# Six weight pieces' low parts and one table field on GpSimd in a vision block with routed experts

## The chip, the cores and the metric

The kernel runs on one core of a Trainium2 chip. The metric is the time of one execution on the device in microseconds (us). The core has TensorE for matrix products, VectorE (DVE in the profile), ScalarE (ACT) and GpSimd (POOL) for elementwise work, and SyncE (SP), whose queue starts most DMAs. Every engine works through its own list of instructions in order; semaphores tie the lists together. Tiles live in SBUF, products land in PSUM.

## What is computed

The reference is one block of a vision transformer for 64 images. Patches are embedded and two class tokens put in front, which makes 38 tokens of 256 features per image, 2432 in all. Then comes attention with 8 heads, and then a feed-forward layer of one shared expert and seven routed ones. The part that the change touches is the last:

```python
def _expert(h, g, u, d):
    return jnp.einsum('...i,hi->...h', jax.nn.silu(h @ g.T) * (h @ u.T), d)
shared_out = _expert(x, sg, su, sd)
probs = jax.nn.softmax(x @ wr.T + rb, axis=-1)
scores, idx = jax.lax.top_k(probs, TOP_K)
scores = scores / scores.sum(axis=-1, keepdims=True)
w = jnp.sum(scores[..., None] * jax.nn.one_hot(idx, E_ROUTED, dtype=x.dtype), axis=-2)
out = shared_out
for e in range(E_ROUTED):
    out = out + w[..., e:e + 1] * _expert(x, rg[e], ru[e], rd[e])
```

Hidden width is 704, two experts of seven are chosen for each token.

## The kernel before

**Numbers in two parts.** Most matrix products are made from fp16 pairs: a number is scaled, rounded to fp16 (the high part), and what rounding lost is rounded again (the low part). Three products of parts replace one in fp32.

**Weight pieces.** The weights of the 8 experts come as 24 pieces of 128 x 1536 fp32 (three for each expert; pieces 0 to 2 are the shared one's). For each piece `n` there are three stages. `load_piece` (lines 428 to 433, SP) brings it into one of the two buffers `w_stage[:, n % 2]`; from piece 2 on it first waits until the low part of piece n - 2 is done. `high_piece` (lines 702 to 713, ScalarE) writes 64 times the piece as fp16 into `w[:, n, 0]`. `low_piece` (lines 954 to 957, VectorE) reads the buffer and the high part and writes the low part into `w[:, n, 1]`:

```python
nc.vector.scalar_tensor_tensor(out=w[:, n, 1], in0=w_stage[:, n % 2], scalar=W_SCALE, in1=w[:, n, 0],
                               op0=ALU.mult, op1=ALU.subtract).then_inc(piece_ready, 1)
```

TensorE waits for all 24 low parts (line 1440) before the routed experts.

**The shared expert** works on 19 tiles of 128 tokens: gates and ups on TensorE, silu on ScalarE, the product on VectorE (`product_a`, line 905; `product_b`, line 918), a high half on ScalarE and a low half (`low_hidden`) on GpSimd for tiles 0 to 12 (line 509) and on VectorE from tile 13 on (line 932), the down product on TensorE (`shared_down`, line 1307), and the result with its residual on VectorE (`shared_results`, line 945). The product of tile 13 waits for the low halves of tile 12.

**The last steps of attention** for a tile of tokens: the sum with the residual on GpSimd (`add_attention`, line 505), statistics on VectorE (`stats4`, line 889), a power on GpSimd (`power`, line 469), the layer norm on ScalarE (`norm4`, line 663), a transpose and the router's product on TensorE (lines 1256 and 1265).

**Routing.** When all tiles' logits are there, VectorE chooses two experts for each token (`choose`, line 979; `finish_routing`, line 989; `split_weights`, line 1023; `growth` is an exponential that ScalarE makes for it, line 715). A table tells each slot of the routed experts which token it holds and with what weight. It is a sum of matrix products over 38 picks, in four chunks. VectorE makes for a chunk the one-hot lanes and five fields of 50 columns for each pick (`hots`, line 1033): field 0 is a comparison, field 1 is field 0 times the token's number, field 2 is field 0 times a part of the weight. GpSimd makes fields 3 and 4 (`low_weight_fields`, line 518) and TensorE adds the chunk up (`fill_table`, line 1348). `read_table` (line 1056, VectorE) turns the sum into indices, and GpSimd's indirect DMAs (`gather`, line 528) fetch the tokens of the first slot tile.

**The routed experts** then run over 25 slot tiles of 256 slots as a pipeline on all engines (line 1444 for TensorE).

**The order** up to the routed experts is written by keys. Each family of stages has a due time for its member n, and each stage an offset to it; `in_order` (line 99) sorts an engine's stages by the sum. Due times are those of `tile_key`, `group_key`, `shared_key` and `piece_key` (lines 77 to 96):

```python
def shared_key(t):
    return 12.525 + 0.8897 * t if t < SHARED_BESIDE else 24.068 + 0.5399 * (t - SHARED_BESIDE)
```

So piece 11 is due at 23.440 and tile 12 of the shared expert at 23.201; ScalarE's high part of a piece has the offset 0.187, VectorE's low part 0.204, GpSimd's low halves of a hidden tile 0.361 and 0.464. The first gather has the key 26.834. SP's loads lie in one list with its stores, sorted in the same way.

Of the kernel before, what the change touches and what calls it, by code (L numbers as in the profile page):

```python
# [16 lines left out]
ACT = mybir.ActivationFunctionType  # L17
X = mybir.AxisListType.X

P = 128  # L20
# [9 lines left out]
TILES = ROWS // P  # L30
# [13 lines left out]
ROUTED, TOP = 7, 2  # L44
# [3 lines left out]
PIECES = 3 * EXPERTS  # L48
# [4 lines left out]
HALF_TILES = SLOT_TILES * SLOT_HALVES  # L53
PICKS = TOP * TILES
CHUNKS = 4
# [3 lines left out]
MIDDLE = ROWS // 2  # L59
W_STEP = 4096.0  # L60

NEVER = -3e38
TAKEN = -1e30

# [8 lines left out]
W_SCALE = 64.0  # L73
# [15 lines left out]
def piece_key(n):  # L89
    if n < 3:  # L90
        return 2.0 + n
    if n < 10:
        return 19.798 + 0.4441 * (n - 3)
    if n < 20:
        return 23.052 + 0.3878 * (n - 10)
    return (26.845, 27.480, 29.018, 31.467)[n - 20]


def in_order(*families):
# [66 lines left out]
def program(nc, a, out):  # L166
# [101 lines left out]
    def sem(name):  # L268
        return ctx.enter_context(nc.semaphore(name))

    def sems(*names):
        return (sem(name) for name in names)
# [16 lines left out]
    aggr3, eps3, root3, shift3, xn0_ready, xT_made, xT_hi, xT_ready, v_made, v_ready = sems(  # L289
        "aggr3", "eps3", "root3", "shift3", "xn0_ready", "xT_made", "xT_hi", "xT_ready", "v_made", "v_ready")  # L290
    piece_loaded, vbd_loaded, o_stored = both("piece_loaded"), both("vbd_loaded"), both("o_stored")
    piece_hi, piece_ready = sems("piece_hi", "piece_ready")
    proj_made, proj_even, proj_odd, score_made, most_ready, centred, exp_ready, total_ready, share_ready, prob_ready = sems(
        "proj_made", "proj_even", "proj_odd", "score_made", "most_ready", "centred", "exp_ready", "total_ready",
        "share_ready", "prob_ready")
# [58 lines left out]
    def _(sp):  # L354
# [73 lines left out]
        def load_piece(n):  # L428
            if n < 2:
                sp.wait_ge(m_qk_ready, 1)  # L430
            else:
                sp.wait_ge(piece_ready, n - 1)
            sp.dma_start(w_stage[:, n % 2], a["pieces"][n]).then_inc(piece_loaded[n % 2], 16)

        def load_shared_residual(t):
# [24 lines left out]
    def _(pool):  # L460
# [48 lines left out]
        def low_hidden(half):  # L509
# [5 lines left out]
                                            ALU.subtract).then_inc(shT_early, 1)  # L515
            return stage

        def low_weight_fields(c):
            pool.wait_ge(hots_made, c + 1)
            picks = range(CHUNK * c, min(CHUNK * c + CHUNK, PICKS))  # L520
            for field in (3, 4):
                last = nc.gpsimd.tensor_tensor(
                    fields[:, c % 2, 0:len(picks), field], fields[:, c % 2, 0:len(picks), 0],
                    part[:, field - 1, picks[0]:picks[-1] + 1].unsqueeze(2).to_broadcast([P, len(picks), HALF_TILES]),
                    ALU.mult)
            last.then_inc(low_fields, 1)

        def gather(t):
# [6 lines left out]
            for half in range(SLOT_HALVES):  # L535
# [10 lines left out]
                 (TILES, shared_key, [(0.361, low_hidden(0)), (0.464, low_hidden(1))]),  # L546
                 once(-0.500, widen_shift), once(2.958, zero_values), once(2.237, zero_slack),
                 once(2.735, zero_products),
                 (CHUNKS, lambda c: 26.5 + 0.3 * c, [(-2.412, low_weight_fields)]),
                 once(26.834, lambda: gather(FIRST_ROUTED)))  # L550

        def add_results(t):
# [24 lines left out]
    def _(act):  # L577
# [124 lines left out]
        def high_piece(n):  # L702
            act.wait_ge(piece_loaded[n % 2], 16 * (n // 2 + 1))
            if n == 3:
                for stored, count in stored_counts(v_stored, TILES) + stored_counts(h0_stored, TILES):
                    act.wait_ge(stored, count)
            if n == 10:
                for pair in range(2):
                    act.wait_ge(o_stored[pair], 16 * GROUPS)
            if n >= 20:  # L710
                covered = -(-((n + 1) * PIECE_BYTES - (PIECES * PIECE_BYTES - TILES * shared_tile_bytes)) // shared_tile_bytes)
                act.wait_ge(sgu_made, 2 * min(covered, TILES))
            nc.scalar.activation(w[:, n, 0], w_stage[:, n % 2], ACT.Copy, scale=W_SCALE).then_inc(piece_hi, 1)  # L713

        def grow():
            act.wait_ge(gap_ready, 1)
# [62 lines left out]
    def _(dve):  # L779
# [172 lines left out]
                                           op0=ALU.mult, op1=ALU.add).then_inc(sy_ready, 1)  # L952

        def low_piece(n):
            dve.wait_ge(piece_hi, n + 1)
            nc.vector.scalar_tensor_tensor(out=w[:, n, 1], in0=w_stage[:, n % 2], scalar=W_SCALE, in1=w[:, n, 0],  # L956
                                           op0=ALU.mult, op1=ALU.subtract).then_inc(piece_ready, 1)

        steps = [0]

# [72 lines left out]
        def hots(c):  # L1033
            if c == 0:
                dve.wait_ge(parts_made, 1)
            if c >= 2:
                dve.wait_ge(table_filled, c - 1)
            picks = slice(CHUNK * c, min(CHUNK * c + CHUNK, PICKS))
            n = picks.stop - picks.start
# [2 lines left out]
            next_step(nc.vector.tensor_tensor(  # L1042
                fields[:, c % 2, 0:n, 0], half_tiles[:].unsqueeze(1).to_broadcast([P, n, HALF_TILES]),
                half_tile[:, picks].unsqueeze(2).to_broadcast([P, n, HALF_TILES]), ALU.is_equal))
            for choice in range(TOP):
                lo, hi = max(picks.start, TILES * choice), min(picks.stop, TILES * choice + TILES)
                if lo < hi:
                    nc.vector.tensor_tensor(
                        fields[:, c % 2, lo - picks.start:hi - picks.start, 1], fields[:, c % 2, lo - picks.start:hi - picks.start, 0],
                        centred_ids[:, lo - TILES * choice:hi - TILES * choice].unsqueeze(2)  # L1050
                        .to_broadcast([P, hi - lo, HALF_TILES]), ALU.mult)
            nc.vector.tensor_tensor(fields[:, c % 2, 0:n, 2], fields[:, c % 2, 0:n, 0],
                                    part[:, 1, picks].unsqueeze(2).to_broadcast([P, n, HALF_TILES]), ALU.mult
                                    ).then_inc(hots_made, 1)
# [78 lines left out]
    def _(pe):  # L1133
# [303 lines left out]
                    last.then_inc(down_made, 1)  # L1437
            return stage

        pe.wait_ge(piece_ready, PIECES)  # L1440
        ends += [nc.values_load(bounds[0:1, e:e + 1], engines=[pe.engine], min_val=0, max_val=SLOT_TILES,
                                skip_runtime_bounds_check_because="they are sums of tile counts")
                 for e in range(ROUTED - 1)]
# [6 lines left out]
def laid_out(i):  # L1450
# [45 lines left out]
    router[..., :ROUTED] = f("L0_ffn_wr").T.reshape(DIM_BLOCKS, P, ROUTED).transpose(1, 0, 2)  # L1496
    router_bias = np.full(EXPERTS, NEVER, np.float32)
    router_bias[:ROUTED] = f("L0_ffn_rb")
# [36 lines left out]
```

## Time and profile before

| | us |
|---|---|
| median of 3 runs | 786.78 (786.17 to 787.5) |
| the profiled execution | 786.46 |
| its span, first to last instruction | 784.6 |
| TensorE busy | 698.2 (89%) |
| VectorE busy | 431.8 (55%) |
| ScalarE busy | 360.5 (46%) |
| GpSimd busy | 295.8 (38%) |

The profile is one execution of the program. A row of a timeline has the start and the length of an instruction (or of several alike, with their count), the engine, the line of the kernel, the operation, and the tile written and those read; in brackets stands how long the engine was idle before it and what ended that. PE is TensorE, PEld its loading of weights. A row of the stretches gives the busy time of each engine between two moments, with the number of instructions, and the mean granted clock of TensorE as a share of full speed.

### The profile page before, as it was taken

What the parts mean: (1) busy time and instruction counts of PE and PEld (TensorE: products, weight loads), DVE (VectorE), ACT (ScalarE), POOL (GpSimd) and SP (SyncE); (2) the same over time, 40 slices, a digit from 0 to 9 for tenths busy, and PEclk for the clock granted to TensorE, in tenths of its full rate; (3) what the DMA queues carried; (4) which work ended last, traced back from release to release, by engine and by line L of the source; (5) the groups of instructions that cost most, each with busy time, mean ns of one, the idle gap of its engine ahead of it and who ended that gap; (6) DMA issues with size and microseconds to landing.
All of it is one profiled execution on the core that took longest, in us unless ns stands there. A gap on an engine that the chain in (4) does not pass through costs nothing.

```text
span 784.6 us, 20010 instructions
## 1 busy us (share of the span) xinstructions
PE 698.2 (89%) x7380; PEld 604.3 (77%) x7380; DVE 431.8 (55%) x955; ACT 360.5 (46%) x665; POOL 295.8 (38%) x377
## 2 busy tenths in 40 slices
PE   3588999999999999998786728999999999999992
PEld 3367888889988989897675616888888888888881
DVE  4577656766655655475588962444444444444441
ACT  3345445446655555574644322444444444444441
POOL 2343333334333432343411440534534534534522
PEclk9689979989999999997897858999999999999996
DMA  5354323333333222246663260323223223313322
GB/s 193 115 141 134 104 76 85 109 87 98 87 87 92 78 71 78 85 142 185 209 204 108 94 187 1 48 36 54 46 35 53 46 34 53 44 37 53 42 28 26
DMA packets 62405, 68.36 MB, mean 87 GB/s; under 512 B 26084, under 2 KB 54796, under 8 KB 62196
## 3 DMA queue, kind: packets, MB, share of 16 engines
q1 hardware_dynamic: 52740, 54.34, 23.2%
q0 software_dynamic: 9600, 13.11, 10.7%
q8 instruction: 45, 0.74, 0.4%
q14 instruction: 20, 0.16, 0.1%
HBM read 45.94 MB, written 21.76 MB: 86 GB/s over the span
## 4 chain that ended last, share of the span: by engine, by line
PE 79%; DVE 10%; ACT 3%; issue 3%; DMA 2%; POOL 2%; SPq 0%; DVEq 0%; ACTq 0%
PE banks L1406 23%; PE banks L1425 10%; PE banks L1279 8%; PE banks L1232 7%; PE banks L1214 6%; PE banks L1166 6%; PE banks L1248 5%; PE banks L1321 4%; PE banks L1432 2%; PE banks L1156 2%; DVE expert_w L956 1%; PE banks L1193 1%; PE banks L1367 1%; DVE prob L879 1%; DVE most L877 1%
## 5 line engine op out<-in xcount | busy, mean ns | idle before, releaser
L1406 PE MATMUL banks<-xh,expert_w 128*128 128x256 f16 x1650 | 194.8, 275 | 10.3 <-issue 10.3
L1406 PEld LDWEIGHTS banks<-xh,expert_w 128*128 x1650 | 160.6, 99 | 32.5 <-issue 10.7
L561 POOL DMA_INDIRECT out<-yo,add_at x50 | 79.8, 1595 | 171.2 <-ACT yo L761 163.6
L1279 PE MATMUL banks<-xTs,expert_w 128*128 128x128 f16 x1254 | 88.5, 233 | 15.3 <-DVE prod_a L915 12.7
L734 ACT ACTIVATE silu<-banks 128x512 f32<-128x512 f32 x75 | 44.8, 597 | 113.2 <-PE banks L1406 113.2
L1425 PE MATMUL banks<-expert_w,hT 128*128 x750 | 94.2, 273 | 2.3 <-DVE hT L1107 2.0
L1279 PEld LDWEIGHTS banks<-xTs,expert_w 128*128 128x128 f16 x1254 | 80.9, 105 | 18.7 <-issue 17.0
L1085 DVE SCALAR_TENSOR_TENSOR prod<-banks,silu 128x512 f32<-128x512 f32 x50 | 34.6, 692 | 91.4 <-ACT silu L734 91.4
L1425 PEld LDWEIGHTS banks<-expert_w,hT 128*128 128x128 f16 x750 | 73.2, 98 | 11.4 <-issue 2.9
L1214 PE MATMUL banks<-xnT,mqk 128*128 128x152 f16 x768 | 65.4, 241 | 6.5 <-DVE prob L879 4.2
L472 POOL TENSOR_TENSOR sd<-mv,pow_consts 128x1 f32<-128x1 f32 x76 | 22.3, 294 | 129.6 <-DVE mv L814 46.6
L1214 PEld LDWEIGHTS banks<-xnT,mqk 128*128 128x128 f16 x768 | 56.8, 104 | 11.3 <-issue 8.8
L1232 PEld LDWEIGHTS banks<-q,k 64*64 64x64 f32 x1024 | 57.7, 138 | 6.2 <-issue 4.6
L1232 PE MATMUL banks<-q,k 64*64 64x38 f32 x1024 | 61.6, 228 | 0.8 <-ACT k L644 0.7
L537 POOL DMA_INDIRECT xg<-xn_d,gather_at x50 | 51.9, 1038 | 18.0 <-issue 11.3
L1166 PE MATMUL banks<-wtok,zT 128*128 128x256 f16 x342 | 49.6, 309 | 5.3 <-DVE zT L827 5.3
L1102 DVE TENSOR_TENSOR hT<-prod,hT 128x512 f16<-128x512 f32 x50 | 34.6, 692 | 35.6 <-ACT hT L744 35.6
L744 ACT ACTIVATE hT<-prod 128x512 f16<-128x512 f32 x50 | 31.5, 630 | 40.6 <-DVE prod L1085 40.6
L956 DVE SCALAR_TENSOR_TENSOR expert_w<-w_stage,expert_w 128x1536 f16<-128x1536 f32 x24 | 43.9, 1828 | 10.2 <-ACT expert_w L713 10.0
L1166 PEld LDWEIGHTS banks<-wtok,zT 128*128 128x128 f16 x342 | 36.5, 110 | 14.5 <-DVE zT L827 6.6
L1248 PE MATMUL banks<-vbd,prob 128*38 128x64 f32 x512 | 46.8, 244 | 0.4 <-issue 0.3
L1248 PEld LDWEIGHTS banks<-vbd,prob 128*38 128x38 f32 x512 | 41.3, 168 | 6.4 <-issue 4.2
(183 smaller groups left out, 1076.6 us busy)
## 6 DMA issues: line engine op xcount, KB each, us to landing
w_stage<-in_pieces SPq DMA_DIRECT2D x24, 768.0 KB, 4.6
pix<-in_patches SPq DMA_DIRECT2D x19, 384.0 KB, 4.4
h_d<-h SPq DMA_DIRECT2D x19, 128.0 KB, 3.8
v_d<-v SPq DMA_DIRECT2D x19, 128.0 KB, 2.0
vbd<-v_d SPq DMA_DIRECT2D x64, 38.0 KB
attn_d<-ob SPq DMA_DIRECT2D x32, 76.0 KB
h1t<-h_d SPq DMA_DIRECT2D x19, 128.0 KB, 2.9
attn_t<-attn_d SPq DMA_DIRECT2D x19, 128.0 KB, 2.9
```

What stands on the lines that cost most here:

```text
L537: pool.indirect_dma_start(xg[:, t.slot, half], None, xn_d[:], bass.IndirectOffsetOnAxis(ap=gather_at[:, at:at + 1], axis=0)).then_inc(xg_l ...
L561: pool.indirect_dma_start(out[:], bass.IndirectOffsetOnAxis(ap=add_at[:, SLOT_HALVES * t.k + half:SLOT_HALVES * t.k + half + 1], axis=0), ...
L734: nc.scalar.activation(silu[:, s], banks[:, 1 + s], ACT.Silu, scale=1 / W_SCALE).then_inc(silu_ready, 1)
L956: nc.vector.scalar_tensor_tensor(out=w[:, n, 1], in0=w_stage[:, n % 2], scalar=W_SCALE, in1=w[:, n, 0], op0=ALU.mult, op1=ALU.subtract).th ...
L1085: last = nc.vector.scalar_tensor_tensor(out=prod[:, s], in0=banks[:, 3 + s], scalar=H_SCALE / W_SCALE, in1=silu[:, s], op0=ALU.mult, op1=A ...
L1166: last = nc.tensor.matmul(banks[:, ZT, 0:DIM], zT[:, t % 2, zp, P * b:P * b + P], wtok[:, wp, b], start=b == 0 and (zp, wp) == (0, 0), sto ...
L1214: last = nc.tensor.matmul(banks[:, PROJ + pair, GROUP * n:GROUP * n + GROUP], mqk[:, mp, d, at:at + P], xnT[:, xp, d, g * GROUP:g * GROUP ...
L1232: last = nc.tensor.matmul(banks[KEY * b:KEY * b + KEY, PROJ + pair, TOKENS * h:TOKENS * h + TOKENS], k64[:, g % 2, at:at + KEY], q64[:, g ...
L1248: last = nc.tensor.matmul(banks[0:TOKENS, MIXED, 2 * VAL * h:2 * VAL * h + 2 * VAL], prob[:, g % 2, pair, h:IMAGE64:HEADS], vbd[:, g % 2, ...
L1279: last = nc.tensor.matmul(banks[:, bank, at:at + P], w[:, d, wp, cols:cols + P], xTs[:, t, xp, d], start=d == 0 and (wp, xp) == (0, 0), st ...
L1406: last = nc.tensor.matmul(banks[:, bank, ROUTED_TILE * block:ROUTED_TILE * block + ROUTED_TILE], pieces(d, wp, slice(cols + P * block, col ...
L1425: nc.tensor.matmul(banks[:, 5 + half, 0:DIM], hT[:, t.slot, hp, block, P * half:P * half + P], pieces(2, wp, slice(DIM * block, DIM * bloc ...
```

## The change

GpSimd takes over the low parts of pieces 8, 11, 14, 17, 20 and 22, and the multiplication for field 1 in all four chunks. For each of the six pieces ScalarE, right behind the high part, multiplies the buffer by 64 in place, so that GpSimd has a plain subtraction; a semaphore of its own (`piece_ready_pool`) counts these low parts, and SP and TensorE wait for both counts. On GpSimd the low parts have the offset 0.1 to the piece's due time, and `low_weight_fields` the offset -1.0 instead of -2.412.

```diff
+POOL_PIECES = (8, 11, 14, 17, 20, 22)
+def low_by(pieces_before):
+    by_pool = sum(n < pieces_before for n in POOL_PIECES)
+    return pieces_before - by_pool, by_pool
@@ load_piece (SP)
-                sp.wait_ge(piece_ready, n - 1)
+                for ready, count in zip((piece_ready, piece_ready_pool), low_by(n - 1)):
+                    if count:
+                        sp.wait_ge(ready, count)
@@ GpSimd
+        def low_piece(n):
+            if n in POOL_PIECES:
+                pool.wait_ge(piece_scaled, POOL_PIECES.index(n) + 1)
+                nc.gpsimd.tensor_tensor(w[:, n, 1], w_stage[:, n % 2], w[:, n, 0], ALU.subtract
+                                        ).then_inc(piece_ready_pool, 1)
@@ low_weight_fields (GpSimd)
+            for choice in range(TOP):
+                lo, hi = max(picks.start, TILES * choice), min(picks.stop, TILES * choice + TILES)
+                if lo < hi:
+                    nc.gpsimd.tensor_tensor(
+                        fields[:, c % 2, lo - picks.start:hi - picks.start, 1], fields[:, c % 2, lo - picks.start:hi - picks.start, 0],
+                        centred_ids[:, lo - TILES * choice:hi - TILES * choice].unsqueeze(2)
+                        .to_broadcast([P, hi - lo, HALF_TILES]), ALU.mult)
@@ order of GpSimd
-                 (CHUNKS, lambda c: 26.5 + 0.3 * c, [(-2.412, low_weight_fields)]),
+                 (CHUNKS, lambda c: 26.5 + 0.3 * c, [(-1.0, low_weight_fields)]),
+                 (PIECES, piece_key, [(0.1, low_piece)]),
@@ high_piece (ScalarE)
+            if n in POOL_PIECES:
+                nc.scalar.activation(w_stage[:, n % 2], w_stage[:, n % 2], ACT.Copy, scale=W_SCALE
+                                     ).then_inc(piece_scaled, 1)
@@ low_piece (VectorE)
+            if n not in POOL_PIECES:
...
@@ hots (VectorE): the five multiplications for field 1 are taken out
...
@@ TensorE, ahead of the routed experts
-        pe.wait_ge(piece_ready, PIECES)
+        for ready, count in zip((piece_ready, piece_ready_pool), low_by(PIECES)):
+            pe.wait_ge(ready, count)
```

## Rows read from the trace of the kernel before

**Rows 1.** The page: the span, and the loads of pieces.

```profile
span 784.6 us, 20010 instructions
...
w_stage<-in_pieces SPq DMA_DIRECT2D x24, 768.0 KB, 4.6
```

**Rows 2.** Busy time by stretch: PE, PEld, DVE, ACT, POOL, then granted clock, DMA share, GB/s.

```profile
419.00:457.00 38.00, 26.42 (x249) 21.99 (x250) 36.47 (x68) 14.84 (x23) 13.90 (x10) 0.77 0.35 108
457.00:473.00 16.00, 2.95 (x13) 1.55 (x10) 6.26 (x6) 3.96 (x4) 6.61 (x7) 0.50 0.53 156
```

**Rows 3.** Groups by line: busy us, mean ns of one, then idle us before.

```profile
L713 ACT ACTIVATE expert_w<-w_stage 128x1536 f16<-128x1536 f32 x24 | 35.4, 1475 | 10.2 <-DMA w_stage<-in_pieces 10.2
...
L497 POOL TENSOR_TENSOR y<-y,g_row 128x256 f32<-128x256 f32 x19 | 13.8, 726 | 28.8 <-ACT y L619 28.8
...
L1040 DVE TENSOR_TENSOR lane_hot<-lanes,lane 128x1280 f16<-128x1280 f32 (+1 forms) x4 | 6.0, 1488 | 0.1
...
L1048 DVE TENSOR_TENSOR fields<-fields,centred_ids 128x500 f16<-128x500 f16 (+3 forms) x5 | 2.7, 552 | 0.1
```

**Rows 4.** Timelines of VectorE and GpSimd at pieces 3 and 18.

```profile
335.37 1.76 DVE L956 SCALAR_TENSOR_TENSOR expert_w<-w_stage,expert_w 128x1536 f16<-128x1536 f32 x1 [0.49 <-ACT expert_w L713]
...
335.74 1.91 POOL L514 TENSOR_TENSOR hTs<-prod_b,hTs 128x256 f16<-128x256 f32 x1
...
440.58 3.90 POOL L522 TENSOR_TENSOR fields<-fields,part 128x500 f16<-128x500 f16 x2 [3.64 <-DVE fields L1052]
...
441.02 2.58 DVE L956 SCALAR_TENSOR_TENSOR expert_w<-w_stage,expert_w 128x1536 f16<-128x1536 f32 x1
```

**Rows 5.** Timelines of all engines, 380 to 393 us, around hidden tile 12.

```profile
380.96 0.72 POOL L507 TENSOR_TENSOR h1t<-h1t,attn_t 128x256 f32<-128x256 f32 x1 [1.64 <-DMA attn_t<-attn_d]
...
386.27 1.16 POOL L514 TENSOR_TENSOR hTs<-prod_a,hTs 128x512 f16<-128x512 f32 x1 [1.43 <-ACT hTs L696]
387.62 0.67 POOL L514 TENSOR_TENSOR hTs<-prod_b,hTs 128x256 f16<-128x256 f32 x1 [0.19 <-ACT hTs L696]
...
387.44 1.47 ACT L713 ACTIVATE expert_w<-w_stage 128x1536 f16<-128x1536 f32 x1
...
390.45 1.80 PE L1321 MATMUL banks<-expert_w,hTs 128*128 128x256 f16 x15
...
392.71 0.42 DVE L950 SCALAR_TENSOR_TENSOR yos<-banks,res 128x256 f32<-128x256 f32 x1 [1.28 <-PE banks L1326]
```

**Rows 6.** Busy time in the stretch behind TensorE's gap at 431.

```profile
435.90:440.50 4.60, 4.60 (x35) 3.99 (x36) 4.52 (x7) 0.51 (x1) 1.04 (x2) 0.52 0.63 199
```

**Rows 7.** Timeline of TensorE in that stretch, with a down product.

```profile
435.90 2.72 PE L1279 MATMUL banks<-xTs,expert_w 128*128 128x128 f16 x24 [4.50 <-DVE prod_a L915]
438.41 2.42 PE L1321 MATMUL banks<-expert_w,hTs 128*128 128x256 f16 x12
```

**Rows 8.** Timelines of ScalarE and VectorE, piece 14 and the choice of experts.

```profile
399.98 1.48 ACT L713 ACTIVATE expert_w<-w_stage 128x1536 f16<-128x1536 f32 x1 [0.21 <-DMA w_stage<-in_pieces]
...
405.75 0.28 DVE L940 TENSOR_TENSOR hTs<-prod_b,hTs 128x128 f16<-128x128 f32 x1
...
406.37 0.31 DVE L973 TENSOR_REDUCE best<-logit 128x19 f32<-128x152 f32 x1
...
413.91 0.18 DVE L991 TENSOR_SCALAR gap<-growth 128x19 f32<-128x19 f32 x1 [0.70 <-ACT growth L718]
```

**Rows 9.** Timelines of VectorE and GpSimd, from the table to the last piece.

```profile
451.81 0.20 DVE L1059 COPY pads<-banks 128x50 f32<-128x50 f32 x1
...
453.81 0.19 DVE L1070 TENSOR_SCALAR slot_weight<-pads 128x50 f32<-128x50 f32 x1
...
454.76 1.74 DVE L956 SCALAR_TENSOR_TENSOR expert_w<-w_stage,expert_w 128x1536 f16<-128x1536 f32 x1
...
455.83 1.51 POOL L537 DMA_INDIRECT xg<-xn_d,gather_at  x1 [0.30 <-issue]
...
468.18 1.76 DVE L956 SCALAR_TENSOR_TENSOR expert_w<-w_stage,expert_w 128x1536 f16<-128x1536 f32 x1 [3.84 <-ACT expert_w L713]
```

More of the change, by code:

```diff
@@ L291, in program @@
     piece_loaded, vbd_loaded, o_stored = both("piece_loaded"), both("vbd_loaded"), both("o_stored")
-    piece_hi, piece_ready = sems("piece_hi", "piece_ready")
+    piece_hi, piece_ready, piece_ready_pool, piece_scaled = sems("piece_hi", "piece_ready", "piece_ready_pool", "piece_scaled")
     proj_made, proj_even, proj_odd, score_made, most_ready, centred, exp_ready, total_ready, share_ready, prob_ready = sems(
@@ L954, in low_piece @@
         def low_piece(n):
-            dve.wait_ge(piece_hi, n + 1)
-            nc.vector.scalar_tensor_tensor(out=w[:, n, 1], in0=w_stage[:, n % 2], scalar=W_SCALE, in1=w[:, n, 0],
-                                           op0=ALU.mult, op1=ALU.subtract).then_inc(piece_ready, 1)
+            if n not in POOL_PIECES:
+                dve.wait_ge(piece_hi, n + 1)
+                nc.vector.scalar_tensor_tensor(out=w[:, n, 1], in0=w_stage[:, n % 2], scalar=W_SCALE, in1=w[:, n, 0],
+                                               op0=ALU.mult, op1=ALU.subtract).then_inc(piece_ready, 1)
         steps = [0]
@@ L1044, in hots @@
                 half_tile[:, picks].unsqueeze(2).to_broadcast([P, n, HALF_TILES]), ALU.is_equal))
[L1045 to L1051, printed above, removed]
             nc.vector.tensor_tensor(fields[:, c % 2, 0:n, 2], fields[:, c % 2, 0:n, 0],
```

## The prediction

> **What bounds the kernel now.** I read the page first, then the busy time by stretch, then the timelines of the engines that the change touches. The profiled execution takes 786.46 us, its span 784.6 [rows 1]; the 1.9 around it I leave alone, and the median of the runs (786.78) is 0.3 above, so I make the sum against 786.46 and add 0.3. From about 473 us to the end TensorE runs the routed experts without gaps, and nothing in that part is edited. The edit lies in the passage before it, 368 to 470 us. There VectorE is the full engine: 36.47 of the 38 us from 419 to 457 busy, TensorE only 26.42 and at a granted clock of 0.77; from 457 to 473 TensorE has 2.95 us of work [rows 2] and everything waits for the last weight pieces. So relief for VectorE could pay, if it reaches the table and the last piece.
>
> **Prices.** A low part on VectorE takes 1.75 us where nothing holds it up (335.37 [rows 4]), a high part on ScalarE 1.475, the multiplication for field 1 0.55 on average over five [rows 3]. VectorE loses six low parts (10.5) and 2.8 of field 1. ScalarE gains six scalings of the same size as a high part: 1.475 each. No row has GpSimd subtracting 1536 columns. The nearest are the same operation on the same types (fp32 minus fp16 to fp16): 1.16 us for 512 columns, 0.67 for 256 [rows 5]. The line through both gives 0.18 + 1536 x 0.00191 = 3.1 us, which I take. Ends: 1.75 (as fast as VectorE) and 4.4 (the 726 ns for 256 columns [rows 3], times six). The GPSIMD Engine Reference of the Trainium skill, section "Elementwise — side-by-side cycle accounting", speaks against the change: it has 4497 ns for a two-input operation on 2048 columns, about half VectorE's rate. That is an estimate of 3.4 us here, and over the five pieces that count below it would make my sum 1.3 us longer.
>
> **The port.** The price alone says too little, as the two engines keep each other out. VectorE's low part runs from 335.37 to 337.13; GpSimd's subtraction of 256 columns, begun at 335.74, takes 1.91 instead of 0.67. The other way, VectorE's low part of piece 18 takes 2.58 instead of 1.75 beside GpSimd's two field multiplications, and these 3.90 [rows 4]: 3.90 less 1.75 and a little waiting is about 0.9 each. So an instruction of VectorE with both inputs in SBUF and one of GpSimd exclude each other for their whole length, and take turns when both have a queue. A 3.1 us hold on GpSimd can cost VectorE more than the 1.75 it saved. VectorE's reads of PSUM (products, results) go on beside it.
>
> **Piece 8** is covered: ScalarE is free for the scaling, and the second layer norm of tile 16 comes about 1 us later, which GpSimd's wait for the next attention rows (1.64 us, to 380.96 [rows 5]) swallows. Its price without that cover is this 1 us. SP's next load leaves about 1 us later too, but VectorE's turn for that piece comes only after those rows.
>
> **Piece 11 is put at a bad place.** By the keys its low part (23.540) stands on GpSimd in front of hidden tile 12's low parts (23.562, 23.665) and the sum for tile 18; but ScalarE has its high part behind tile 12's own high halves. That begins at 387.44 [rows 5]; high part and scaling end at 390.4, GpSimd's low part at 393.5. The hidden tile's first low part, at 386.27 before, comes at 393.5 and ends at 394.7. TensorE's shared down product of tile 12 (18 matmuls from 390.45) needs it: 394.7 - 390.45 = **+4.2 us**. Behind it wait VectorE's shared result (392.71 before), and in VectorE's order the statistics of tile 18, the last router row and the routing. In the 38 us of [rows 2] VectorE has only 1.5 us of gaps to take a delay up in, so it is carried on.
>
> **TensorE's clock.** A gap of this size is followed by half speed: from 435.9 the granted clock is 0.52 for 4.6 us (the 1.2 GHz level) [rows 6], behind a gap of 4.50 us, and 12 matmuls of a down product take 2.42 us there, 202 ns each [rows 7], against 1.80 for 15 [rows 5], 120 ns. For 18 that is 18 x 0.082 = **+1.5**; ends 0 and 1.5. From here I count in times of before, with 5.7 added to all.
>
> **Piece 14.** High part 399.98 to 401.46, scaling to 402.9, GpSimd 402.9 to 406.0. The products of tiles 14 and 15 run beside it, but the two short subtractions ahead of choosing the experts (0.62 together) must wait to 406.0. Choosing starts at 406.6 instead of 406.37 [rows 8]: **+0.2**, where 1.75 was saved. Then the gates come early and the 0.70 wait for the growth [rows 8] goes, **-0.6** net.
>
> **The table.** Chunk 0's field 1 saves VectorE 0.6, but its next instruction (chunk 1's lanes, 1.4 us) then waits for three multiplications on GpSimd instead of two, and ends where it did, 431.4. Chunk 1 without field 1 and without piece 17 brings the end of tile 17's product forward by 0.6 + 1.75 = 2.4, to 433.3. From here both engines queue for the port. GpSimd has chunk 1's four multiplications (field 1 falls in two parts there), then piece 17, then chunks 2 and 3 with three each; VectorE has two short subtractions, chunk 2's lanes, field 0 and field 2 (1.4, 0.6, 0.6, by [rows 3]), a hidden low part and piece 18. In turns: chunk 2's lanes 435.3 to 436.7, the fourth multiplication to 437.6, field 0 to 438.2, **piece 17 to 441.3**, field 2 to 441.9, hidden part to 442.6, a multiplication to 443.5, piece 18 to 445.2. It ended at 443.60 [rows 4]: 1.6 late. Chunk 3's three multiplications then take turns with two short subtractions and piece 19, and are done at 454.0; TensorE's last table products (1.0) end at 455.1, where reading the table began at 451.81 [rows 9]: **+3.3**, the -0.4 of the paragraph above included.
>
> **The last pieces.** The table was read at 454.0, and the first gather held GpSimd to 457.34 [rows 9]. In GpSimd's order piece 20's low part stands behind that gather; on VectorE it ended at 456.5, ahead of it. From table read: gather 3.3, piece 20's low part 3.1, load of piece 22 4.6 [rows 1], high part and scaling 2.9, low part of piece 22 3.1: 17.0. Beside the latter VectorE must do piece 23, whose load was freed by piece 21 (held up by 20's low part) and whose high part comes behind 22's scaling; kept out by the port, it ends 1.75 later: 18.8. Before, 454.0 to the end of piece 23 (468.18 + 1.76) [rows 9] was 15.9: **+2.9**. The later gathers behind piece 22 on GpSimd have some 8 us until TensorE wants them, and cost nothing.
>
> **The sum:** 4.2 + 1.5 + 3.3 + 2.9 = 11.9; 786.46 + 11.9 + 0.3 = 798.7. Five holds count (11, 14, 17, 20, 22). At 1.75 each the sum loses 1.35 x 5 = 6.8 (791.9); at 4.4 it gains 6.5 (805).
>
> **Rivals.** (a) The wait at piece 11 is swallowed, because waits for DMAs and ScalarE around it cover it. For: GpSimd's own gaps of 1.64 and 1.43 us. Against: the tile's result waits for TensorE [rows 5], not for a DMA. Without 4.2 + 1.5: 793.0. (b) The port holds only instructions as short as those seen, and 3.1 us of GpSimd runs beside VectorE. Then VectorE saves 1.75 + 1.75 + 2.4 = 5.9 before the table, and the tail is 17.0 against 15.9: 5.7 - 5.9 + 1.1 = 0.9, 787.7. Against: both directions in [rows 4]. (c) Faster: VectorE alone sets the pace from 397. Its relief decides if it meets the table with the port free and piece 11's delay is not inherited, that is if the shared result of tile 12 still starts near 392.71: -5.9 + 1.1 = -4.8, 782.0. For it speaks 36.47 of 38; against it the order on GpSimd. (d) That the edit does not do what it says is excluded by the code: the six low parts leave VectorE's list.
>
> **How the numbers follow.** My forecast 0.73, (a) 0.14, (b) 0.08, (c) 0.05. The range takes in (a) and the bounds of the GpSimd price nearly to their ends: 791.0 to 803.5, 0.83 of it inside by these cases. A measurement tells 0.2%, 1.6 us, from no change: faster 0.05, same 0.06 (of (b)), slower 0.89.
>
> **What would show it.** In the profile after: 18 low parts on VectorE, six of about 3.1 us on GpSimd; hidden tile 12's first low part after 393 and TensorE's gap of 4 us ahead of its down product, at half clock behind it; choosing the experts some 5.9 later; VectorE instructions of 3 to 4 us around piece 17; piece 20's low part after the first gather; routed experts from about 485. If tile 12's down product still starts near 390.5, piece 11's step is wrong; if VectorE's two-input instructions keep their length beside a low part on GpSimd, the port step is.

## The result, and the profile of the changed kernel

Over 20 runs of each the changed kernel takes 792.47 us (788.22 to 797.69), the kernel before 783.74 (778.44 to 787.5). The ratio on record is 1.0121 [1.009, 1.0151]; times 783.74 that is +9.5 us (7.1 to 11.8), where the two medians differ by 8.7. Slower was forecast, by 11.9. The three runs known ahead of the prediction (786.78) lie 3 us above the median of the 20, so it is the difference that is compared from here on, not the time.

The page of the changed kernel, to be held against [rows 1]. Its profiled execution takes 791.78 us.

```profile
span 790.0 us, 20031 instructions
```

Spans of single executions are a poor ruler here. ScalarE's high part of piece 8, ahead of which nothing is edited, begins at 368.56 in the execution of before, at 365.23 in this one, and between 360.5 and 369.1 over the ten profiles of this study. These differences go with TensorE's granted clock between 100 and 200 us: it is 0.98 in the three executions in which piece 8 begins at 360.5 to 361.8, and 0.91 to 0.93 in the seven others, with TensorE busy for 95.6 us in all of them. Busy time in that stretch (PE, PEld, DVE, ACT, POOL, then granted clock, DMA share, GB/s), of the kernel before and of the one in which piece 11 stands later:

```profile
100.00:200.00 100.00, 95.58 (x1152) 84.14 (x1149) 63.65 (x180) 51.27 (x102) 36.10 (x71) 0.91 0.33 92
...
100.00:200.00 100.00, 95.58 (x1227) 84.23 (x1225) 67.72 (x190) 54.08 (x106) 37.70 (x75) 0.98 0.37 102
```

So each stretch is measured from there, between instructions that every kernel has. This table is worked out from the starts in the timelines (the "last low part" is its end). "Before" has two executions of the same kernel.

```text
us                                                    before   before, again   after
piece 8's high part  -> piece 11's high part           18.88       18.50       18.44
piece 11's high part -> shared result of tile 12        5.27        5.42       11.06
shared result        -> choosing the experts           13.66       13.65       13.85
choosing             -> reading the table              45.44       45.44       46.35
reading the table    -> last low part                  18.13       16.91       20.45
last low part        -> first routed matmul             3.10        3.19        3.19
sum                                                   104.48      103.11      113.34
first routed matmul  -> end of the span               311.56      310.29      311.43
```

The passage is 8.9 to 10.2 us longer, which answers to the 9.5 of the runs. Behind it no loss is to be seen (the last row), and ahead of it nothing is edited. Three stretches hold it: around piece 11, the table, the tail. Without any edit in them these stretches vary too: the one around piece 11 from 5.25 to 6.22 over six executions, the table from 45.44 to 45.64 over four, the tail from 16.4 to 18.2 over five. Piece 8 costs nothing that shows in the first row.

**Piece 11.** Timelines of the changed kernel around hidden tile 12 (start, length, engine, line, operation, idle time before with what ended it): GpSimd, TensorE, VectorE. They answer to [rows 5]. The first row is ScalarE's.

```profile
381.80 0.61 ACT L720 ACTIVATE hTs<-prod_a 128x512 f16<-128x512 f32 x1
...
386.58 3.10 POOL L531 TENSOR_TENSOR expert_w<-w_stage,expert_w 128x1536 f16<-128x1536 f32 x1 [5.52 <-ACT w_stage L739]
389.63 1.16 POOL L524 TENSOR_TENSOR hTs<-prod_a,hTs 128x512 f16<-128x512 f32 x1
...
390.84 3.38 PE L1342 MATMUL banks<-expert_w,hTs 128*128 128x256 f16 x15 [3.05 <-POOL hTs L524]
394.16 0.53 PE L1347 MATMUL banks<-expert_w,hTs 64*128 64x256 f16 x3
...
394.73 0.42 DVE L977 SCALAR_TENSOR_TENSOR yos<-banks,res 128x256 f32<-128x256 f32 x1 [2.49 <-PE banks L1347]
```

The reader is to see GpSimd idle for 5.52 us, standing before the wait for ScalarE's scaling (line 739), while the 512 columns of the hidden tile, whose high half is there at 382.41, come behind that wait, at 389.63. TensorE waits for them. Its 18 matmuls then last from 390.84 to 394.69, 3.85 us, where 2.26 were enough before (390.45 to the start of VectorE's result, 392.71, in [rows 5]).

Busy time by stretch, of the changed kernel: these matmuls but the last few, choosing to reading the table, and the tail.

```profile
390.84:394.00 3.16, 3.16 (x15) 2.11 (x15) 0.69 (x1) 0.63 (x1) 1.26 (x2) 0.50 0.77 271
408.58:454.93 46.35, 30.43 (x335) 25.87 (x332) 43.72 (x83) 17.90 (x27) 22.00 (x14) 0.82 0.36 112
454.93:478.57 23.64, 4.06 (x21) 2.58 (x22) 10.21 (x20) 7.71 (x8) 12.62 (x9) 0.59 0.39 132
```

The same of the kernel before: these matmuls, and choosing to reading the table.

```profile
390.45:392.70 2.25, 2.25 (x27) 1.66 (x23) 0.98 (x3) 1.16 (x2) 0.84 (x1) 1.00 0.54 54
406.37:451.81 45.44, 32.74 (x357) 27.99 (x354) 42.35 (x90) 16.90 (x26) 11.51 (x8) 0.78 0.34 109
```

Behind the gap the granted clock is 0.50, the lower level of 1.2 GHz, where it was 1.00 before. And from choosing to the table VectorE is busy 43.72 us of 46.35, against 42.35 of 45.44 before, although the five multiplications for field 1 (2.8 [rows 3]) and the low part of piece 17 (1.75) have left it: its other instructions have grown by some 6 us in all (43.72 - 42.35 + 2.8 + 1.75). The rows below show them longer where GpSimd reads beside them; the prediction's name for that is the port.

**Piece 14.** Timelines of the changed kernel, GpSimd and VectorE, ahead of choosing the experts ([rows 8]).

```profile
405.00 3.10 POOL L531 TENSOR_TENSOR expert_w<-w_stage,expert_w 128x1536 f16<-128x1536 f32 x1 [6.61 <-ACT w_stage L739]
...
406.67 1.58 DVE L967 TENSOR_TENSOR hTs<-prod_b,hTs 128x128 f16<-128x128 f32 x1
...
408.58 0.31 DVE L1001 TENSOR_REDUCE best<-logit 128x19 f32<-128x152 f32 x1
```

A subtraction of 128 columns that took 0.28 before [rows 8] lasts 1.58: it ends 0.15 us behind GpSimd's low part, and choosing the experts stands behind it.

**The table.** Timelines of VectorE and GpSimd in the changed kernel, chunks 1 and 2 of the table and the end of chunk 3. They answer to [rows 4].

```profile
429.52 1.48 DVE L1068 TENSOR_TENSOR lane_hot<-lanes,lane 128x1280 f16<-128x1280 f32 x1
...
429.61 3.70 POOL L545 TENSOR_TENSOR fields<-fields,part 128x500 f16<-128x500 f16 x2
...
430.92 1.50 DVE L1070 TENSOR_TENSOR fields<-half_tiles,half_tile 128x500 f16<-128x500 f32 x1
432.46 1.39 DVE L1073 TENSOR_TENSOR fields<-fields,part 128x500 f16<-128x500 f16 x1
...
438.39 3.53 POOL L531 TENSOR_TENSOR expert_w<-w_stage,expert_w 128x1536 f16<-128x1536 f32 x1
...
438.99 3.46 DVE L1073 TENSOR_TENSOR fields<-fields,part 128x500 f16<-128x500 f16 x1
...
450.49 3.24 POOL L545 TENSOR_TENSOR fields<-fields,part 128x400 f16<-128x400 f16 x2
...
452.93 1.34 DVE L964 TENSOR_TENSOR hTs<-prod_a,hTs 128x512 f16<-128x512 f32 x1
454.93 0.21 DVE L1080 COPY pads<-banks 128x50 f32<-128x50 f32 x1 [0.66 <-PE banks L1375]
```

Piece 17's low part keeps field 2 of chunk 2 for 3.46 us, as the walk of the prediction had it. The first two lines are what it did not have: VectorE's lanes of chunk 1 run at their full speed from 429.52, ahead of the second and third multiplication of GpSimd, which wait (3.70 for two). In the last rows GpSimd's multiplications for chunk 3 end at 453.73, the last hidden half on VectorE takes 1.34, and reading then waits 0.66 for TensorE. In the kernel before that half took 0.68, and the reading began right behind it (451.81 [rows 9]):

```profile
451.20 0.68 DVE L937 TENSOR_TENSOR hTs<-prod_a,hTs 128x512 f16<-128x512 f32 x1
```

**The tail.** Timelines of GpSimd, ScalarE, VectorE and TensorE in the changed kernel, the last pieces ([rows 9]).

```profile
458.97 1.02 POOL L560 DMA_INDIRECT xg<-xn_d,gather_at  x1 [0.30 <-issue]
460.01 3.10 POOL L531 TENSOR_TENSOR expert_w<-w_stage,expert_w 128x1536 f16<-128x1536 f32 x1
...
470.67 3.10 POOL L531 TENSOR_TENSOR expert_w<-w_stage,expert_w 128x1536 f16<-128x1536 f32 x1 [7.56 <-ACT w_stage L739]
...
472.82 2.56 DVE L984 SCALAR_TENSOR_TENSOR expert_w<-w_stage,expert_w 128x1536 f16<-128x1536 f32 x1 [8.08 <-ACT expert_w L737]
478.57 5.59 PE L1427 MATMUL banks<-xh,expert_w 128*128 128x256 f16 x30 [15.54 <-issue]
```

Piece 20's low part stands behind the first gather and ends at 463.11, where on VectorE it ended at 456.5 [rows 9]; piece 22's load can only follow it (ScalarE starts on it 4.6 later), and beside 22's low part on GpSimd the last one on VectorE takes 2.56, 0.8 more than its 1.75.

### The profile page after: what moved, and what is told of

Its sections match the earlier page's. It is cut to its first block, busy times and chain, and to the rows that moved or that the text cites. A ratio compares the mean times of both kernels' runs of the same rounds, so it can differ in the third digit from the quotient of the medians.

```text
span 790.0 us, 20031 instructions
## 1 busy us (share of the span) xinstructions
PE 690.4 (87%) x7380; PEld 598.3 (76%) x7380; DVE 428.9 (54%) x944; ACT 368.3 (47%) x671; POOL 320.5 (41%) x388
## 4 chain that ended last, share of the span: by engine, by line
PE 77%; DVE 8%; issue 3%; POOL 3%; DMA 3%; ACT 3%; SPq 1%; DVEq 0%; ACTq 0%; POOLq 0%
PE banks L1427 23%; PE banks L1446 10%; PE banks L1253 7%; PE banks L1300 6%; PE banks L1235 6%; PE banks L1187 6%; PE banks L1269 5%; PE banks L1342 3%; PE banks L1453 2%; PE banks L1177 2%; PE banks L1388 1%; PE banks L1214 1%; DVE expert_w L984 1%; DMA vbd<-v_d 1%; POOL fields L545 1%
## 5 line engine op out<-in xcount | busy, mean ns | idle before, releaser
L1427 PEld LDWEIGHTS banks<-xh,expert_w 128*128 x1650 | 160.5, 99 | 37.7 <-issue 15.9
L1300 PE MATMUL banks<-xTs,expert_w 128*128 128x128 f16 x1254 | 86.8, 230 | 11.8 <-DVE prod_a L942 8.7
L1446 PEld LDWEIGHTS banks<-expert_w,hT 128*128 128x128 f16 x750 | 73.2, 98 | 11.4 <-issue 2.9
L482 POOL TENSOR_TENSOR sd<-mv,pow_consts 128x1 f32<-128x1 f32 x76 | 22.4, 295 | 128.1 <-DVE mv L841 45.1
L1235 PE MATMUL banks<-xnT,mqk 128*128 128x152 f16 x768 | 63.6, 237 | 6.2 <-DVE prob L906 3.6
L1235 PEld LDWEIGHTS banks<-xnT,mqk 128*128 128x128 f16 x768 | 55.0, 102 | 10.8 <-issue 8.3
L560 POOL DMA_INDIRECT xg<-xn_d,gather_at x50 | 50.3, 1005 | 15.2 <-issue 11.5
L485 POOL TENSOR_TENSOR r<-sd,pow_consts 128x1 f32<-128x1 f32 x76 | 43.8, 577 | 5.9
```

The lines of the kernel that those rows point to most:

```text
L485: nc.gpsimd.tensor_tensor(root[:, t % 2], shifted[:, t % 2], pow_consts[:, 0:1], ALU.pow).then_inc(done, 1)
L560: pool.indirect_dma_start(xg[:, t.slot, half], None, xn_d[:], bass.IndirectOffsetOnAxis(ap=gather_at[:, at:at + 1], axis=0)).then_inc(xg_l ...
L1235: last = nc.tensor.matmul(banks[:, PROJ + pair, GROUP * n:GROUP * n + GROUP], mqk[:, mp, d, at:at + P], xnT[:, xp, d, g * GROUP:g * GROUP ...
L1300: last = nc.tensor.matmul(banks[:, bank, at:at + P], w[:, d, wp, cols:cols + P], xTs[:, t, xp, d], start=d == 0 and (wp, xp) == (0, 0), st ...
L1427: last = nc.tensor.matmul(banks[:, bank, ROUTED_TILE * block:ROUTED_TILE * block + ROUTED_TILE], pieces(d, wp, slice(cols + P * block, col ...
L1446: nc.tensor.matmul(banks[:, 5 + half, 0:DIM], hT[:, t.slot, hp, block, P * half:P * half + P], pieces(2, wp, slice(DIM * block, DIM * bloc ...
```

## The experiments

Seven edited kernels, and the kernel before once more. The theory was that three places cost the time (piece 11's place in GpSimd's order, the table's queue for the port, the tail behind the first gather), each as the prediction says. The rivals: that the port alone makes the loss, and that what is lost at one place is swallowed at the next. Ratios are to the kernel before, run on the same chip. In the profiles I read the same stretches as above.

### Piece 11 behind the hidden tile

All of the change, but piece 11's low part stands on GpSimd behind tile 12's two low halves.

```diff
-                 (PIECES, piece_key, [(0.1, low_piece)]),
+                 (PIECES, lambda n: 23.6 if n == 11 else piece_key(n), [(0.1, low_piece)]),
```

> The changed kernel with piece 11's low part behind hidden tile 12's two low halves on GpSimd (key 23.70 instead of 23.54), all else as changed. Theory (the place on GpSimd costs 4.2 us of waiting and 1.5 us of half clock): the down product of tile 12 starts as in the kernel before, about 3 us after piece 11's high part begins instead of 7; tile 18's residual sum is still some 1 us late. 4.6 us less than the changed kernel: +0.6% against the kernel before, where the change itself has +1.2%. Rival (the wait is swallowed by other waits): no gain, still +1.2%.

Measured: 1.0101 [1.0061, 1.0141]. The expected +0.6% lies at the lower end of the interval, the rival's +1.2% well inside it: the ratio does not tell the kernel from the change itself. The profile does: from piece 11's high part to the result of tile 12 it has 5.20 us, as before (5.27), so the whole 5.8 of that stretch come from this one place in the order. But the next stretch, to choosing the experts, is 15.40 instead of 13.85. GpSimd, VectorE and TensorE in this kernel, and in the last two rows TensorE in the kernel before:

```profile
382.25 3.11 POOL L531 TENSOR_TENSOR expert_w<-w_stage,expert_w 128x1536 f16<-128x1536 f32 x1 [2.08 <-ACT w_stage L739]
385.31 0.73 POOL L517 TENSOR_TENSOR h1t<-h1t,attn_t 128x256 f32<-128x256 f32 x1
...
384.53 0.42 DVE L977 SCALAR_TENSOR_TENSOR yos<-banks,res 128x256 f32<-128x256 f32 x1 [1.10 <-PE banks L1347]
...
390.29 0.44 PE L1283 MATMUL banks<-ident,xn 128*128 128x128 f32 x2 [2.00 <-ACT xn L692]
390.97 2.60 PE L1300 MATMUL banks<-xTs,expert_w 128*128 128x128 f16 x24 [0.25 <-DVE prod_a L942]
...
397.26 0.44 PE L1262 MATMUL banks<-ident,xn 128*128 128x128 f32 x2 [0.79 <-ACT xn L668]
397.95 1.50 PE L1279 MATMUL banks<-xTs,expert_w 128*128 128x128 f16 x24 [0.25 <-DVE prod_a L915]
```

The low part now holds up the sum of tile 18, which begins 0.78 behind the shared result, where before it began 2.3 ahead of it. TensorE waits 2.00 for that tile's normalized rows instead of 0.79, and its next 24 matmuls take 2.60 instead of 1.50, at a granted clock of 0.53 instead of 1.00. So the whole passage is 109.44: 3.9 of the 5.8 are regained, where 4.6 were expected. A later place moves part of the wait to the next user of GpSimd.

### Piece 11 alone

Field 1 is back on VectorE, and only piece 11 goes to GpSimd.

```diff
-POOL_PIECES = (8, 11, 14, 17, 20, 22)
+POOL_PIECES = (11,)
...
-                 (CHUNKS, lambda c: 26.5 + 0.3 * c, [(-1.0, low_weight_fields)]),
+                 (CHUNKS, lambda c: 26.5 + 0.3 * c, [(-2.412, low_weight_fields)]),
...
```

> The kernel before with piece 11's low part alone moved to GpSimd at the changed kernel's place (field 1 and the other pieces stay on VectorE). Theory: the 5.7 us from piece 11's high part to tile 12's shared result arise by this piece alone and are carried to the end: +5.7 us, +0.7%. Rival (swallowed later): within 1 us, +0.1%.

Measured: 1.0066 [1.0038, 1.0095], +5.2 us; +0.7% was expected, and the rival's +0.1% is outside. The stretch to tile 12's result is 11.34, the others are as before (13.65, 45.64, 16.67). TensorE in this kernel:

```profile
387.28 3.38 PE L1342 MATMUL banks<-expert_w,hTs 128*128 128x256 f16 x15 [4.12 <-POOL hTs L524]
```

One low part taken off VectorE, the full engine of this passage, costs 5.2 us, because of what stands behind it on GpSimd. The gap and the slow matmuls are there without any other part of the change.

### Field 1 with pieces 14 and 17

Field 1 stays on GpSimd; pieces 8, 11, 20 and 22 are back on VectorE.

```diff
-POOL_PIECES = (8, 11, 14, 17, 20, 22)
+POOL_PIECES = (14, 17)
```

> The kernel before with field 1 and the low parts of pieces 14 and 17 alone moved to GpSimd. The prediction's walk of the port has the table read 3.3 us later, +0.4%. By the trace of the changed kernel (piece 14 +0.2, the wait for growth -0.8, the rest some +1.7) it is about 1.1 us, +0.15%. If VectorE's relief counted and the port did not: -5 us, -0.6%.

Measured: 1.0045 [1.0016, 1.0074], +3.5 us. The interval goes from +1.3 to +5.8 us: the walk's 3.3 lies in its middle, the other theory's 1.1 just below it. The profile stands between the two: choosing to reading the table is 47.27, +1.8, piece 14 costs its 0.2 (13.84), and the stretch of piece 11, where this kernel has no edit, has 0.8 to 0.95 more. That stretch is 6.06 in the last kernel of this study too, without an edit there. The whole passage is 105.32, 0.8 to 2.2 longer than before. VectorE in this kernel:

```profile
434.23 3.46 DVE L1073 TENSOR_TENSOR fields<-fields,part 128x500 f16<-128x500 f16 x1
...
450.81 0.21 DVE L1080 COPY pads<-banks 128x50 f32<-128x50 f32 x1 [1.31 <-PE banks L1375]
```

Field 2 is held for the same 3.46; the wait for TensorE's last table products is 1.31 here and 0.66 in the changed kernel, which is most of the difference between +1.8 and +0.9.

### Field 1 alone

All low parts are back on VectorE.

```diff
-POOL_PIECES = (8, 11, 14, 17, 20, 22)
+POOL_PIECES = ()
...
```

> The kernel before with field 1's multiplications alone moved to GpSimd; all low parts stay on VectorE. VectorE loses 2.7 us of instructions and GpSimd holds the port some 4 us more. By turns at the port: the table is read within 1 us of before, 0% +-0.15%. If VectorE's relief counted: 2.4 us earlier, -0.3%.

Measured: 1.0026 [0.9987, 1.0065]; choosing to reading the table 46.14, +0.7. The whole passage is 106.59, but 1.1 to 1.4 of what it has more than before stand ahead of piece 11's high part, where nothing is edited. The interval holds both no change and the whole of the table's loss, so this run does not tell these two apart; a gain of more than 0.13%, and with it the rival's -0.3%, is excluded. The multiplications that left VectorE did not pay. VectorE in this kernel, ahead of reading the table:

```profile
448.82 1.33 DVE L963 TENSOR_TENSOR hTs<-prod_a,hTs 128x512 f16<-128x512 f32 x1
450.82 0.21 DVE L1079 COPY pads<-banks 128x50 f32<-128x50 f32 x1 [0.66 <-PE banks L1374]
```

The long last half and the wait of 0.66 are those of the changed kernel, with no low part on GpSimd.

### Pieces 20 and 22 alone

Field 1 and the other four pieces are back on VectorE.

```diff
-POOL_PIECES = (8, 11, 14, 17, 20, 22)
+POOL_PIECES = (20, 22)
...
-                 (CHUNKS, lambda c: 26.5 + 0.3 * c, [(-1.0, low_weight_fields)]),
+                 (CHUNKS, lambda c: 26.5 + 0.3 * c, [(-2.412, low_weight_fields)]),
...
```

> The kernel before with the low parts of pieces 20 and 22 alone moved to GpSimd. Theory (piece 20 waits behind the first gather, ScalarE scales piece 22 on the path, piece 23 is kept out by the port): from reading the table to the last low part 20.5 us instead of 18.1, +2.3 to +2.9 us, +0.3 to 0.4%. Rival (the last load decides and hides it): no difference.

Measured: 1.0057 [1.0027, 1.0086], +4.5 us (2.1 to 6.7); the expected 2.3 to 2.9 lie in the lower part of the interval. From reading the table to the last low part 20.25, where the five executions with an unedited tail have 16.4 to 18.2; all earlier stretches are as before. GpSimd and VectorE in this kernel:

```profile
449.96 3.10 POOL L531 TENSOR_TENSOR expert_w<-w_stage,expert_w 128x1536 f16<-128x1536 f32 x1
...
460.45 3.09 POOL L531 TENSOR_TENSOR expert_w<-w_stage,expert_w 128x1536 f16<-128x1536 f32 x1 [7.40 <-ACT w_stage L732]
...
462.25 2.90 DVE L977 SCALAR_TENSOR_TENSOR expert_w<-w_stage,expert_w 128x1536 f16<-128x1536 f32 x1 [7.57 <-ACT expert_w L730]
```

It is the picture of the changed kernel: piece 20's low part behind the first gather (which ends at 449.93), then load, scaling, low part, and VectorE's last one held 1.15 us. The tail's loss needs nothing of the table's.

### GpSimd writes and does not read

All of the change, but each of the six low parts on GpSimd is two fills with zeros of the same 1536 columns, one behind the other. The low parts of these six pieces are left out of the computation.

```diff
-                nc.gpsimd.tensor_tensor(w[:, n, 1], w_stage[:, n % 2], w[:, n, 0], ALU.subtract
-                                        ).then_inc(piece_ready_pool, 1)
+                nc.gpsimd.memset(w[:, n, 1], 0.0).then_inc(piece_filled, 1)
+                pool.wait_ge(piece_filled, POOL_PIECES.index(n) + 1)
+                nc.gpsimd.memset(w[:, n, 1], 0.0).then_inc(piece_ready_pool, 1)
...
```

> The changed kernel, but on GpSimd each of the six low parts is two fills of its target with zero, one after the other, after the same wait. The six subtractions are left out: these low parts are zero. A fill reads nothing from SBUF. Theory (the port keeps out an instruction of VectorE with two inputs in SBUF only while GpSimd reads there): the waits of VectorE at pieces 14 (1.3 us), 17 (2.8) and 20, 22 (1.6 each, piece 21's and 23's low parts) are gone, while piece 11's place stays; from piece 8's high part to TensorE's start some 4 us less than in the changed kernel, +0.7% against the kernel before. Rival (GpSimd holds VectorE whatever it does, or VectorE was late for other reasons): the same lengths on VectorE as in the changed kernel, +1.2%.

Measured: 1.0033 [0.9997, 1.0068]; the expected +0.7% lies just above the interval. Of the 9.5 us some 7 are gone by the runs, 4.8 by the profiles (108.52 against 113.34). GpSimd and VectorE in this kernel, at pieces 14, 17 and 23:

```profile
408.90 1.38 POOL L531 MEMSET expert_w<- 128x1536 f16 x1 [6.58 <-ACT w_stage L740]
410.33 1.38 POOL L533 MEMSET expert_w<- 128x1536 f16 x1
410.60 0.28 DVE L968 TENSOR_TENSOR hTs<-prod_b,hTs 128x128 f16<-128x128 f32 x1
...
441.94 0.68 DVE L1074 TENSOR_TENSOR fields<-fields,part 128x500 f16<-128x500 f16 x1
...
472.25 1.76 DVE L985 SCALAR_TENSOR_TENSOR expert_w<-w_stage,expert_w 128x1536 f16<-128x1536 f32 x1 [8.48 <-ACT expert_w L738]
```

The two fills hold GpSimd 2.81 us, nearly as long as the subtraction (3.10), and VectorE's instructions beside them keep their length: 0.28 where 1.58 stood, 0.68 where 3.46 stood, 1.76 where 2.56 stood. So it is GpSimd's reading, and not its being busy, that made them long. The Trainium skill, "SBUF — State Buffer", section "Who interferes with whom", says that a VectorE instruction with two inputs in SBUF contends with a GpSimd instruction that reads SBUF, and not with one that only writes it; these rows agree. Piece 11's stretch stays at 11.05, so its price is one of order and not of the port. Without that reading the relief of VectorE does show: 12.55 from the shared result to choosing (13.65 before) and 43.89 from choosing to the table (45.44), 2.65 together.

### The kernel before, once more

No edit; for the spread of one kernel between executions.

> The kernel before once more, for a second profile of it: which of the lengths between piece 8 and TensorE's start of the routed experts vary by themselves. Theory: what lies ahead of piece 8 varies by several us, the lengths behind it by 1 us or so, except that the last loads take 4.5 to 5.7 us.

Measured: 784.3 us. Its stretches stand in the first table: those of the passage agree with the other execution to 0.4 us, but for the tail, 16.91 against 18.13. In the first one it is 5.67 us from the last load's issue (460.99) to ScalarE's high part (466.66), where a load usually lands in 4.6 [rows 1]. The prediction's 15.9 for the tail of before was taken from that execution, and was long by about a microsecond.

### The late pieces ahead of the table, all on VectorE

The kernel before with the same work on the same engines; only the places of pieces 18 to 23 in the orders of VectorE, ScalarE and SP are earlier, ahead of parts of the table.

```diff
+LOW_AT = {18: 26.20, 19: 26.30, 20: 26.54, 21: 27.02, 22: 27.30}
+HIGH_AT = {19: 26.43, 20: 26.50, 21: 27.05, 22: 27.10}
+LOAD_AT = {23: 27.20}
...
-                 (PIECES, piece_key, [(0.187, high_piece)]),
+                 (PIECES, lambda n: HIGH_AT.get(n, piece_key(n) + 0.187), [(0.0, high_piece)]),
...
-                 (PIECES, piece_key, [(0.204, low_piece)]),
+                 (PIECES, lambda n: LOW_AT.get(n, piece_key(n) + 0.204), [(0.0, low_piece)]),
```

> The kernel before with the same work on the same engines, but the late pieces ahead of the table in the lists: VectorE's low parts of pieces 18 to 22 right when their high parts are there (20 ahead of chunk 3, 21 ahead of the last hidden tile), ScalarE's high parts of 19 to 22 and SP's load of 23 to match. If the last pieces' loads set the start of the routed experts and the table has slack: piece 23 ends some 4 us earlier, -0.4 to -0.6%. If the table sets it: it is read 2 us later, 0 to +0.3%.

Measured: 0.9958 [0.9921, 0.9996], 781.29 us: faster than both kernels, against the kernel before by an interval that only just leaves out no change. VectorE and TensorE in this kernel:

```profile
454.41 0.21 DVE L1063 COPY pads<-banks 128x50 f32<-128x50 f32 x1 [0.66 <-PE banks L1358]
...
465.17 1.76 DVE L960 SCALAR_TENSOR_TENSOR expert_w<-w_stage,expert_w 128x1536 f16<-128x1536 f32 x1 [3.26 <-ACT expert_w L717]
...
470.13 5.08 PE L1410 MATMUL banks<-xh,expert_w 128*128 128x256 f16 x23 [4.94 <-issue]
```

The table is read 2.3 us later (47.72 behind choosing), and the tail is 12.52 instead of 16.9 to 18.1 in the two executions of before. The passage is 101.93, 1.2 to 2.6 shorter than before. What limits the tail is the chain of loads, each of which needs the low part two pieces ahead of it, and not the amount of work on VectorE, which was busy for only 6.26 of the 16 us there [rows 2].

## Why the prediction came out as it did

The direction was right, and the size was off by 2.4 us: +11.9 forecast, +9.5 (7.1 to 11.8) measured. One term of the sum was clearly mis-sized, the table. The terms against the profiles:

```text
us                              forecast    change against the two of before
piece 11: wait and clock        4.2 + 1.5       5.6 to 5.8
piece 14                           0.2          0.2
growth and table                   3.1          0.9
tail                               2.9          2.3 to 3.5
```

**Price on GpSimd.** 3.1 us from a line through two smaller sizes; measured 3.10 wherever nothing kept it from the port, 3.17 on average over the six. Both ends of the forecast's bound (1.75, 4.4) were far off, and the line was right. The prediction's estimate of 3.4, worked out from the Trainium skill's GPSIMD Engine Reference, section "Elementwise — side-by-side cycle accounting", was too high by 0.3; the measured duration decides.

**Piece 11.** Right in mechanism and in size: TensorE's down product begins behind GpSimd's low half, 7.17 behind piece 11's high part instead of 3.01 (4.2 more, as forecast), and its 18 matmuls take 3.85 instead of 2.25, 1.6 more (1.5 forecast). The kernel with piece 11 alone shows it by itself (+5.2 by the runs). The agreement to a tenth is luck, as the stretch varies by one microsecond without an edit. TensorE's gap was 3.05 us and not the 4 foretold, since its matmuls ahead of it ended later than before; with piece 11 alone it was 4.12.

**Piece 14 and the growth.** Choosing begins 0.2 later, as forecast, behind a short subtraction of VectorE that is held to the end of the low part. From choosing to the growth row 6.77 us instead of 7.54, -0.8; forecast -0.6.

**The table** is the step that failed. It said that chunk 1's lanes would wait "for three multiplications on GpSimd instead of two" and end "where it did, 431.4", 24.8 behind choosing. In the trace they end at 431.00, 22.4 behind choosing: they came behind the first of the three alone and waited for none (1.48). The engines alternate from the first multiplication on (then 1.50 and 1.39 for fields 0 and 2, 0.68 without a wait); the prediction used taking turns behind this point, but not at it. Part of the 2.4 was lost again, as fields 0 and 2 then alternated with the multiplications left over. By the end of piece 18's low part the walk was 1.6 too late: 38.6 behind choosing (445.2 - 406.6) by the forecast, 37.0 (445.55 - 408.58) in the trace, 37.2 (443.60 - 406.37) before. So piece 17's hold on field 2, which is there as foretold (3.46), made nothing late: what had left VectorE paid for it. The loss of 0.9 comes behind, in chunk 3: three multiplications on GpSimd instead of two, a last hidden half of 1.34 instead of 0.68, and a wait of 0.66 for TensorE's last products, while piece 19's low part takes 2.30 in both kernels. That makes 9.4 from piece 18's end to reading, 8.2 before; the forecast had 9.9. Field 1 alone, with piece 17 on VectorE, gives the same half and the same wait (+0.7), so by the profiles most of the loss is field 1's.

**The tail.** From the end of reading (457.13) to the last low part 18.25, forecast 18.8: gather to 459.99, piece 20's low part to 463.11, load to 467.74, high part and scaling to 470.60, low part to 473.77, and VectorE's last one 1.6 later, 1.75 forecast. The tail of before was taken from one execution with a slow last load, so the loss may be rather 3.5 than 2.3; the 2.9 lies between.

**The rivals.** (a) fell by the trace: the wait at piece 11 was not swallowed, 5.6 us of it reach tile 12's result and all that follows. Its time, +0.8%, is below the interval as well. (b) and (c) fell with the held instructions (1.58, 3.46, 2.56); the kernel whose GpSimd only writes shows what (b) had supposed, VectorE keeping its lengths beside the moved pieces, and it comes out at +0.33% [-0.03, +0.68], with (b)'s +0.1% in its interval. (c)'s condition, a free port and tile 12's result in time, was met by none of these kernels, so what relief of VectorE would give under it is not measured.

**What stays open.** The parts alone add to +1.7% (0.66, 0.45 and 0.57, each to about 0.3), the whole is +1.2%. By the profiles their stretches add to 10.1 to 11.4 us, the whole passage to 8.9 to 10.2. So this can be chance, or a small overlap of the delays; it isn't shown which. The table's term rests on profiles, +0.9 in the changed kernel and +1.8 alone; by the runs of the kernel with field 1 and pieces 14 and 17 the 3.3 forecast cannot be excluded. The ratio of the kernel with piece 11 moved (1.0101) doesn't confirm the 3.9 us that its profile regains. Nor is it shown why the granted clock ahead of piece 8, and with it that piece's start, varies between executions.

## What to carry to other kernels

Work that is moved to an idle engine costs what stands behind it in that engine's order, so ask first who waits for the next entry of the list: here one of six equal moves made over half of the loss. An engine whose reads keep out the full one's is not free, however idle it looks; count a two-input read on it as held time on both. And where the last thing is a chain of loads, each waiting for a buffer, the order of the releases was worth more here than relief of the engine that makes them: bringing the late pieces forward, with nothing moved, was the only version that came out faster, by 0.4% (0.04 to 0.79).

## What the runs showed of the hardware

- VectorE and GpSimd, both with a queue for the port, go by turns of one instruction each in these rows: in the changed kernel a multiplication, then 1.48 us of lanes, then the next multiplication (3.70 us for two).
- A GpSimd fill of 1536 fp16 columns takes 1.38 us and held up none of VectorE's instructions shown beside it; a subtraction with two inputs of the same size takes 3.10 and a two-input instruction of 0.68 that met it lasted 3.46.
- The duration of GpSimd's subtraction (fp32 minus fp16 to fp16) lies on one line for 256 columns (0.67 us), 512 (1.16) and 1536 (3.10).
